# Domain bias of a two-layer expert kernel moved into the second up matmul, and a shorter inverse-root chain on VectorE

## The chip, the cores and the metric

The kernel runs on one core of a Trainium2 chip. The metric is the time of one execution on the device in microseconds; the median of three runs before the change is 346.09 (345.75 to 346.36). One further execution was profiled: it took 345.27 us, and its records span 343.6 us. All rows below are from that one.

## The reference

Two layers on 64 sequences of 64 tokens with 256 features. Each sequence has a domain (16 of them) for the first layer and an expert (8) for the second.

```
# layer 0, per sequence with its domain
hidden = gelu(x @ down_W.T + down_b)                       # 256 -> 64
hidden = hidden @ expert_W[dom].T + expert_b[dom] + domain_emb[dom]
x = layernorm(hidden @ up_W.T + up_b + x) * ln_gamma + ln_beta
# layer 1, per sequence with its expert
h = gelu(x @ Wi[e] + bi[e])                                # 256 -> 1024
r = h @ Wo[e] + bo[e] + x
out = layernorm(r) * gamma[e] + beta[e]
```

A domain outside of 0 to 15 leaves `hidden` without the matrix and its bias, and takes the nearest domain's embedding.

## The kernel before

The program first sorts the sequences by expert, on the chip: one-hot rows, prefix sums by small matmuls, and a table of row numbers and codes (`idx`) in SBUF. The sorted sequences stand in 72 slots, two to a pair, so there are 36 pairs of 128 rows (two sequences of 64 tokens), all of one expert each. All loads of inputs are gathers by that table, issued by SyncE four pairs ahead. The 1 MB weights of an expert are kept in a ring of three places; GpSimd's queue loads them in rounds, one for each new expert (seven rounds after the first expert).

Matmuls are made exact to about float32 by splitting: a value is rounded to the format fp32r ("hi"), the remainder is a second fp32r value ("lo"), and hi x hi, hi x lo and lo x hi are added up in PSUM. For the weights GpSimd computes the remainder with a negation of the hi part over 128x2048 (`negate`, L458) and a DMA that adds the raw weights to it. For activations ScalarE writes hi and VectorE subtracts.

Work is pipelined by turns. In turn t, TensorE, ScalarE and VectorE do for different pairs: the down projection and the domain's matrix of pair t (`ps_l0`; the profile calls it `ps_l`), the up projection and first layer norm of pair t-1, the transposes of its normalised rows `y_sb` and the inner matmuls of pair t-2, the transposes of the inner result and the gelu of pair t-3, the outer matmuls and second layer norm of pair t-4. Turns 0 to 3 fill the pipeline, turns 36 to 39 drain it; turns 4 to 35 run in a hardware loop of eight passes with four turns each. At the head of each pass each engine reads its numbers from `idx` into registers. The order on each engine is written out by hand; semaphores between engines are the only coupling.

What the steps below touch:

- TensorE: L934 to L913 outer matmuls of pair t-4; L947 and L948 the two up matmuls, which read `z_parts` and `z_rows`; L958 the transposes of `y_sb`, which wait for VectorE's write at L830; L967 down projection; L925 transposes of the inner result; L883 to L888 inner matmuls; L987 the domain's matrix.
- ScalarE: `domains_high` (L575) evacuates the domain's result with the sequence's bias into `z_parts` (128 rows, of which the upper 64 become the remainder) and `z_rows` (64 rows); L554 `ht_hi`, L565 the evacuation of the inner matmuls.
- VectorE: `domains_low` (L742) the remainder in `z_parts`; L730 the two halves of `ht_lo`; L791 to L825 the chain of ten linked steps that computes the inverse square roots of both layers' variances, by an integer guess, a cubic step and a Newton step; each waits for the one before. L830 writes `y_sb`, L836 the result `o_sb`. L775 and L780 aggregate the variances of the two layers, L779 is a small step between them.
- GpSimd: from the third round on, it waits before the loads of a round until the ring's place is free, which it knows by a count of `o_sb` writes (L469).

Of the pair's two sequences each has its own bias, a column of `dom_bias` (128 x 72), so ScalarE and VectorE do this step once for each half of 64 columns. `up_b` enters by rows of ones in `z_rows` (33 rows, from row 64) against `up_b` and its remainder in `up_rest`.

Of the kernel before, what the change touches and what calls it, by code (L numbers as in the profile page):

```python
# [45 lines left out]
ZK = A + LOROW + 1  # L46
# [49 lines left out]
def sort_constants():  # L96
# [13 lines left out]
    put("iota_dom", np.arange(NDT) - 1)  # L110
# [11 lines left out]
def bass_adapter_moe(nc, x, x_t, ids, sort_c, small, dom_w, ln_gamma, ln_beta, wi, wo, gamma, beta, out):  # L122
    with ExitStack() as ctx:
# [27 lines left out]
        is_dom = sb("is_dom", [NSEQ, NDT])  # L151
# [60 lines left out]
        by_var = sb("by_var", [P, 2, 2])  # L212
# [16 lines left out]
        ps_dom_hot = ps_yt[0:NDT, 16:16 + NSLOT]  # L229
        ps_dom_bias = ps_ht[:, 0, 0:NSLOT]  # L230
# [373 lines left out]
        def _(dve):  # L604
            links = [0]

            def link(ins):
# [75 lines left out]
            dve.wait_ge(s_small_hi, 3)  # L683
# [1 line left out]
            nc.vector.tensor_tensor(up_rest[A + LOROW:ZK, :], up_rest_raw[A + LOROW:ZK], up_rest[A + LOROW:ZK, :],
# [361 lines left out]
```

## Time and profile before

| engine | busy us | share of the span | instructions |
|---|---|---|---|
| TensorE (matmul) | 305.2 | 89% | 2004 |
| VectorE | 283.5 | 83% | 1020 |
| ScalarE | 229.1 | 67% | 730 |
| GpSimd | 76.4 | 22% | 100 |

| | us |
|---|---|
| profiled execution | 345.27 |
| its span | 343.6 |
| median of the runs | 346.09 |

In the chain of work that ended last, TensorE has 73% of the span, VectorE 10%, "issue" 6%, ScalarE 5%. The busy shares say little by themselves: VectorE's 83% contain steps that were stretched because they stood still, and TensorE's matmuls overlap. The granted TensorE clock is at full speed in the slices of the span up to the last.

Times in rows are from the span's start. A matmul shows as one instruction of some 0.3 to 0.6 us, but starts of matmuls that follow each other are closer.

### The profile page before, as it was taken

The page shows a single profiled execution, that of the slowest core. Times are in us where ns is not written, and L with a number is a line of the kernel's source. Part 1 is how long each engine was busy: PE and PEld are TensorE (multiplying, and loading weights), DVE is VectorE, ACT ScalarE, POOL GpSimd, SP SyncE. Part 2 cuts the span into 40 slices and gives each one's busy share as a digit, 9 for nine tenths or more (in the row PEclk, how much of TensorE's full clock was granted, in tenths as well). Part 3 has the DMA queues.
Part 4 walks back from the last instruction along what each step waited for, and adds up shares of the span by engine and source line. Part 5 has one row for each costly group of instructions (what it writes and reads, how often), then busy time and mean ns, then how long its engine had stood idle before and what let it go on. Part 6 is the DMA issues. An engine that isn't in the chain of part 4 may idle for free.

```text
span 343.6 us, 9646 instructions
## 1 busy us (share of the span) xinstructions
PE 305.2 (89%) x2004; PEld 266.6 (78%) x2005; DVE 283.5 (83%) x1020; ACT 229.1 (67%) x730; POOL 76.4 (22%) x100
## 2 busy tenths in 40 slices
PE   1247999999998998899999999999899999999990
PEld 1136788878877887688788888887788888888880
DVE  3857888898989889978988898888978888888865
ACT  2343777767767777777777777777777777777760
POOL 3022334060533326024501541006300000000000
PEclk9999999999999999999999999999999999999997
DMA  5959995999799799979989997929962222210001
GB/s 137 285 112 348 310 218 146 359 285 209 247 346 242 163 365 312 219 251 277 247 189 296 273 240 170 314 74 278 233 148 66 60 53 53 54 23 21 19 17 31
DMA packets 44574, 66.04 MB, mean 192 GB/s; under 512 B 5712, under 2 KB 36240, under 8 KB 42768
## 3 DMA queue, kind: packets, MB, share of 16 engines
q0 software_dynamic: 16320, 48.24, 53.1%
q1 hardware_dynamic: 27872, 17.31, 20.7%
q10 hardware_dynamic: 368, 0.33, 0.4%
q8 instruction: 5, 0.08, 0.1%
q14 instruction: 9, 0.07, 0.1%
HBM read 46.46 MB, written 4.72 MB: 149 GB/s over the span
## 4 chain that ended last, share of the span: by engine, by line
PE 73%; DVE 10%; issue 6%; ACT 5%; DMA 3%; SPq 0%; DVEq 0%; ACTq 0%
PE ps_wo L908 10%; PE ps_wi L883 8%; PE ps_wo L913 8%; PE ps_wo L909 8%; PE ps_wi L884 8%; PE ps_wi L888 8%; PE ps_ht L925 8%; PE ps_l L967 5%; PE ps_yt L958 3%; PE ps_wo L934 3%; ACT ht_sb L546 3%; PE ps_l L987 2%; DVE by_half L823 2%; DMA xt_sb<-in_x_t 2%; DMA sort_sb<-in_sort_c 1%
## 5 line engine op out<-in xcount | busy, mean ns | idle before, releaser
L546 ACT ACTIVATE ht_sb<-ps_ht,small_sb 128x128 f32<-128x128 f32 x288 | 81.5, 367 | 2.3 <-PE ps_ht L925 1.5
L908 PE MATMUL ps_wo<-wo_sb,ht_hi 128*128 x288 | 75.8, 296 | 0.3
L909 PE MATMUL ps_wo<-wo_sb,ht_hi 128*128 x288 | 72.2, 283 | 0.0
L531 ACT ACTIVATE yt_hi<-ps_yt 128x256 fp32r<-128x256 f32 x36 | 13.8, 385 | 79.3 <-PE ps_yt L958 79.3
L883 PE MATMUL ps_wi<-wi_sb,yt_hi 128*128 x144 | 63.2, 439 | 0.0
L908 PEld LDWEIGHTS ps_wo<-wo_sb,ht_hi 128*128 128x128 f32 x288 | 54.3, 188 | 5.2 <-issue 1.1
L884 PE MATMUL ps_wi<-wi_sb,yt_hi 128*128 x144 | 57.2, 397 | 0.0
L730 DVE TENSOR_TENSOR ht_lo<-ht_sb,ht_hi 128x512 fp32r<-128x512 f32 x72 | 52.7, 731 | 3.6 <-ACT ht_hi L554 2.5
L909 PEld LDWEIGHTS ps_wo<-wo_sb,ht_hi 128*128 128x128 f32 x288 | 54.5, 189 | 0.0
L913 PE MATMUL ps_wo<-wo_sb,ht_lo 128*128 x288 | 46.5, 283 | 1.3 <-DVE ht_lo L730 1.3
L554 ACT ACTIVATE ht_hi<-ht_sb 128x512 fp32r<-128x512 f32 x72 | 46.1, 640 | 0.2
L888 PE MATMUL ps_wi<-wi_sb,yt_lo 128*128 x144 | 44.7, 391 | 0.0
L913 PEld LDWEIGHTS ps_wo<-wo_sb,ht_lo 128*128 128x128 f32 x288 | 39.7, 190 | 1.7 <-DVE ht_lo L730 1.7
L565 ACT ACTIVATE h_sb<-ps_wi 128x512 f32<-128x512 f32 x72 | 39.5, 614 | 0.0
L925 PE MATMUL ps_ht<-small_sb,h_sb 128*128 128x128 f32 x288 | 37.3, 273 | 0.0
L925 PEld LDWEIGHTS ps_ht<-small_sb,h_sb 128*128 128x128 f32 x288 | 32.7, 141 | 0.0
L888 PEld LDWEIGHTS ps_wi<-wi_sb,yt_lo 128*128 128x128 f32 x144 | 27.2, 189 | 6.6
L884 PEld LDWEIGHTS ps_wi<-wi_sb,yt_hi 128*128 128x128 f32 x144 | 27.6, 192 | 3.4
L883 PEld LDWEIGHTS ps_wi<-wi_sb,yt_hi 128*128 128x128 f32 x144 | 27.5, 191 | 3.3 <-issue 0.2
L742 DVE SCALAR_TENSOR_TENSOR z_parts<-ps_l,dom_bias,z_parts 64x64 fp32r<-64x64 f32 x72 | 17.8, 289 | 14.5 <-ACT z_parts L575 13.6
L967 PE MATMUL ps_l<-xt_sb,small_sb 128*128 128x128 f32 x144 | 23.5, 288 | 6.4 <-DMA xt_sb<-in_x_t 6.4
L537 ACT ACTIVATE g_sb<-ps_l,small_sb 64x64 f32<-64x64 f32 x72 | 22.3, 309 | 5.5 <-PE ps_l L967 2.9
(137 smaller groups left out, 519.1 us busy)
## 6 DMA issues: line engine op xcount, KB each, us to landing
wi_raw<-in_wi POOLq DMA_DIRECT2D x8, 1024.0 KB, 5.7
wo_raw<-in_wo POOLq DMA_DIRECT2D x8, 1024.0 KB, 8.6
wi_sb<-in_wi POOLq DMA_DIRECT2D x7, 1024.0 KB, 10.8
wo_sb<-in_wo POOLq DMA_DIRECT2D x7, 1024.0 KB, 14.5
wi_sb<-wi_raw POOLq DMA_DIRECT2D x7, 1024.0 KB, 8.6
wo_sb<-wo_raw POOLq DMA_DIRECT2D x7, 1024.0 KB, 9.5
xt_sb<-in_x_t SPq DMA_DIRECT2D x72, 64.0 KB, 4.6
x_sb<-in_x SPq DMA_DIRECT2D x72, 64.0 KB, 5.0
```

The costliest lines, as they stand in the source:

```text
L546: last = nc.scalar.activation(ht_sb[:, at:at + P], ps_ht[:, n, c * P:c * P + P], ACT.Gelu, bias=bi_sb[:, ds(expert * NIC + (n * CPB + c), 1)])
L554: nc.scalar.activation(ht_hi[:, part], ht_sb[:, part], ACT.Copy).then_inc(s_hthi, 1)
L565: nc.scalar.activation(h_sb[:, n * BANK:n * BANK + BANK], ps_wi[:, n, :], ACT.Copy).then_inc(s_inner, 1)
L730: nc.vector.tensor_tensor(ht_lo[:, part], ht_sb[:, part], ht_hi[:, part], ALU.subtract).then_inc(s_htlo, 1)
L883: mm(o, yt_hi[:, rows], wi_sb[:, ds(at + (c * INNER + n * BANK), BANK)], start=(c == 0), stop=False)
L884: mm(o, yt_hi[:, rows], wi_sb[:, ds(at + (WSZ + c * INNER + n * BANK), BANK)], start=False, stop=False)
L888: last = mm(o, yt_lo[:, c * P:c * P + P], wi_sb[:, ds(at + (c * INNER + n * BANK), BANK)], start=False, stop=(c == NDC - 1))
L908: mm(o, ht_hi[:, c * P:c * P + P], wo_sb[:, ds(wo_at + c * D, D)], start=False, stop=False)
L909: mm(o, ht_hi[:, c * P:c * P + P], wo_sb[:, ds(wo_at + (WSZ + c * D), D)], start=False, stop=False)
L913: last = mm(o, ht_lo[:, c * P:c * P + P], wo_sb[:, ds(wo_at + c * D, D)], start=False, stop=(c == NIC - 1))
L925: last = nc.tensor.transpose(ps_ht[:, n, c * P:c * P + P], h_sb[:, at:at + P], ident)
L967: last = mm(ps_l0[:, 0:P], down_sb[:, c * 2 * A:(c + 1) * 2 * A], xt_sb[:, k, :, c, :], start=(c == 0), stop=(c == NDC - 1))
```

## The change

The bias of a domain (`expert_b` and embedding) is no longer added to the domain's result. It is multiplied through the up projection once, ahead of the turns: `dom_b_sb` (18 domains x 64) is transposed twice by small matmuls into `ps_dom_t`, copied by VectorE into two blocks of columns of `dom_t_sb` whose 65th row is one, and multiplied with `up_rest`'s raw rows (64 rows of `up_W.T`, one of `up_b`). ScalarE rounds the 64 resulting rows into rows 64 to 127 of `up_rest`, and VectorE makes of the last 32 the remainder. In each turn, rows 64 to 127 of `z_rows` are then the one-hot columns of the pair's two sequences (`dom_hot`, now 128 x 72, each domain twice), copied by ScalarE over 64 columns each. The second up matmul adds bias and `up_b` with them. With no bias to add, `z_parts` and `z_rows` are evacuated in one pass each over both sequences, and the remainder is one subtraction.

On VectorE the product with -0.5 is taken into the multiplication by the variance, and the sum with 1.5 into the last one: nine linked steps. The second layer's aggregate moves behind the first layer's scaling step, which takes the place of the small step L779; in the last turns, which have no first layer, the small step stays.

```diff
-ZK = A + LOROW + 1
+ZK = P
-NORM_STEPS = 10
+NORM_STEPS = 9
...
+    dom = np.full(P, -2)
+    dom[A:A + NDT] = dom[A + LOROW:A + LOROW + NDT] = np.arange(NDT) - 1
...
-        is_dom = sb("is_dom", [NSEQ, NDT])
+        is_dom = sb("is_dom", [NSEQ, P])
-        dom_hot = sb("dom_hot", [NDT, NSLOT])
+        dom_hot = sb("dom_hot", [P, NSLOT])
...
# ScalarE, ahead of the turns
-            nc.scalar.activation(up_rest[A:ZK, :], up_rest_raw[A:ZK], ACT.Copy).then_inc(s_small_hi, 1)
             nc.scalar.activation(bo_sb[:], bo_raw, ACT.Copy).then_inc(s_small_hi, 1)
-            nc.scalar.activation(z_rows[A:ZK, :], small_part("one")[A:ZK].to_broadcast([ZK - A, P]),
-                                 ACT.Copy).then_inc(s_small_hi, 1)
-            act.wait_ge(s_dom_bias_mm, 1)
-            nc.scalar.activation(dom_bias[:], ps_dom_bias, ACT.Copy).then_inc(s_dom_bias, 1)
+            act.wait_ge(s_dom_rows_mm, 1)
+            nc.scalar.activation(up_rest[A:P, :], ps_dom_rows[A:P], ACT.Copy).then_inc(s_dom_rows, 1)
...
# ScalarE, in a turn
-                        for tile, n, done in ((z_parts, 2 * A, s_zhi), (z_rows, A, s_z)):
-                            for s in range(2):
-                                rows = slice(SEQ * s, SEQ * s + SEQ)
-                                last = nc.scalar.activation(tile[0:n, rows], ps_l0[0:n, P + SEQ * s:P + SEQ * s + SEQ],
-                                                            ACT.Identity, bias=dom_bias[0:n, ds(pair * 2 + s, 1)])
-                            last.then_inc(done, 1)
+                        nc.scalar.activation(z_parts[:], ps_l0[:, P:2 * P], ACT.Copy).then_inc(s_zhi, 1)
+                        nc.scalar.activation(z_rows[0:A, :], ps_l0[0:A, P:2 * P], ACT.Copy)
+                        nc.scalar.activation(z_rows[A:P, :].rearrange("d (s t) -> d s t", s=2),
+                                             dom_hot[A:P, ds(pair * 2, 2)].unsqueeze(2).to_broadcast([P - A, 2, SEQ]),
+                                             ACT.Copy).then_inc(s_z, 1)
...
# VectorE, ahead of the turns
+            dve.wait_ge(s_dom_t_mm, 1)
+            dve.wait_ge(s_dom_t, 1)
+            nc.vector.tensor_copy(dom_t_sb[0:A, A:P].rearrange("a (h d) -> a h d", h=2)[:, :, 0:NDT],
+                                  ps_dom_t.rearrange("a (h d) -> a h d", h=2)[:, :, 0:NDT]).then_inc(s_dom_t, 1)
...
+            dve.wait_ge(s_dom_rows, 1)
+            nc.vector.tensor_tensor(up_rest[A + LOROW:P, :], ps_dom_rows[A + LOROW:P], up_rest[A + LOROW:P, :],
                                     ALU.subtract)
...
# VectorE, in a turn
-                        for s in range(2):
-                            second = z_parts[A:2 * A, SEQ * s:SEQ * s + SEQ]
-                            last = nc.vector.scalar_tensor_tensor(
-                                second, ps_l0[A:2 * A, P + SEQ * s:P + SEQ * s + SEQ],
-                                dom_bias[A:2 * A, ds(pair * 2 + s, 1)], second, ALU.add, ALU.subtract)
-                        last.then_inc(s_zlo, 1)
+                        nc.vector.tensor_tensor(z_parts[A:2 * A, :], ps_l0[A:2 * A, P:2 * P], z_parts[A:2 * A, :],
+                                                ALU.subtract).then_inc(s_zlo, 1)
...
-                    nc.vector.tensor_tensor(waited_dve[:], zero[:], zero[:], ALU.add)
-                    nc.vector.bn_aggr(mv[:, 0, :], stats[:, 0, :]).then_inc(s_mean1, 1)
                 if has(t, 1):
                     wait(dve, s_mean0, pair)
                     nc.vector.scalar_tensor_tensor(t0[:], r0[:], mv[:, 1, 0:1], ln_g_sb[:], ALU.subtract, ALU.mult)\
                         .then_inc(s_t0, 1)
+                elif has(t, LAG):
+                    nc.vector.tensor_tensor(waited_dve[:], zero[:], zero[:], ALU.add)
+                if has(t, LAG):
+                    nc.vector.bn_aggr(mv[:, 0, :], stats[:, 0, :]).then_inc(s_mean1, 1)
...
-                linked(nc.vector.tensor_tensor(by_var[:, 1, :], square[:, 1, :], var[:], ALU.mult))
+                linked(nc.vector.scalar_tensor_tensor(by_half[:], square[:, 1, :], -0.5, var[:], ALU.mult, ALU.mult))
                 if not drained:
                     low(1)
                 wait_linked()
-                linked(nc.vector.tensor_scalar(by_half[:], by_var[:, 1, :], -0.5, 1.5, ALU.mult, ALU.add))
-                wait_linked()
-                linked(nc.vector.tensor_tensor(guess[:, 2, :], by_half[:], guess[:, 1, :], ALU.mult))
+                linked(nc.vector.scalar_tensor_tensor(guess[:, 2, :], by_half[:], 1.5, guess[:, 1, :],
+                                                      ALU.add, ALU.mult))
...
# TensorE, ahead of the turns
-            mm(ps_dom_bias, dom_b_sb[:], dom_hot[:], start=True, stop=True).then_inc(s_dom_bias_mm, 1)
-            pe.wait_ge(s_dom_bias, 1)
+            for at in (0, LOROW):
+                last = mm(ps_dom_t[:, at:at + NDT], dom_b_sb[:, 0:A], ident[0:NDT, 0:NDT], start=True, stop=True)
+            last.then_inc(s_dom_t_mm, 1)
+            pe.wait_ge(s_dom_t, 2)
+            mm(ps_dom_rows, dom_t_sb[:], small_part("up_rest", A + 1), start=True, stop=True).then_inc(s_dom_rows_mm, 1)
```

Line numbers from the second half of the file on differ by a few between the two kernels. VectorE in a turn, from the cubic step's end to the write of `y_sb` (here in turn 2 of the filling, where `ht_lo` is not yet there), before:

```order
L812 SCALAR_TENSOR_TENSOR guess<-cubic,guess 128x2
L742 SCALAR_TENSOR_TENSOR z_parts<-ps_l,dom_bias,z_parts 64x64
L742 SCALAR_TENSOR_TENSOR z_parts<-ps_l,dom_bias,z_parts 64x64
L817 TENSOR_TENSOR square<-guess 128x2
L819 TENSOR_TENSOR by_var<-square,var 128x2
L823 TENSOR_SCALAR by_half<-by_var 128x2
L825 TENSOR_TENSOR guess<-by_half,guess 128x2
L830 SCALAR_TENSOR_TENSOR y_sb<-t,guess,ln_b_sb 128x256
```

and after:

```order
L814 SCALAR_TENSOR_TENSOR guess<-cubic,guess 128x2
L744 TENSOR_TENSOR z_parts<-ps_l,z_parts 64x128
L819 TENSOR_TENSOR square<-guess 128x2
L821 SCALAR_TENSOR_TENSOR by_half<-square,var 128x2
L825 SCALAR_TENSOR_TENSOR guess<-by_half,guess 128x2
L831 SCALAR_TENSOR_TENSOR y_sb<-t,guess,ln_b_sb 128x256
```

Six steps stand where eight stood; in a turn of the loop the second half of `ht_lo` comes behind L819 before, behind L821 after.

VectorE in a turn of the loop, from the statistics to the variance add (`mv` is mean and variance, `t` the scaled rows), before:

```order
L770 BN_STATS stats<-r 128x6
L775 BN_AGGR mv<-stats 128x2
L779 TENSOR_TENSOR waited_dve<-zero 1x1
L780 BN_AGGR mv<-stats 128x2
L783 SCALAR_TENSOR_TENSOR t<-r,mv,ln_g_sb 128x256
L791 TENSOR_TENSOR var<-mv,eps 128x2
```

and after:

```order
L770 BN_STATS stats<-r 128x6
L775 BN_AGGR mv<-stats 128x2
L781 SCALAR_TENSOR_TENSOR t<-r,mv,ln_g_sb 128x256
L786 BN_AGGR mv<-stats 128x2
L793 TENSOR_TENSOR var<-mv,eps 128x2
```

The scaling moved one place up, and the aggregate that the variance add reads stands right ahead of it.

ScalarE in a turn of the loop, between the last gelu piece and the second `ht_hi` (ISA rows compute addresses), before:

```order
L546 ACTIVATE ht_sb<-ps_ht,small_sb 128x128
L575 ISA
L575 ACTIVATE z_parts<-ps_l,dom_bias 128x64
L575 ISA
L575 ACTIVATE z_parts<-ps_l,dom_bias 128x64
L575 ACTIVATE z_rows<-ps_l,dom_bias 64x64 x2
L554 ACTIVATE ht_hi<-ht_sb 128x512
```

and after:

```order
L546 ACTIVATE ht_sb<-ps_ht,small_sb 128x128
L572 ACTIVATE z_parts<-ps_l 128x128
L573 ACTIVATE z_rows<-ps_l 64x128
L574 ISA
L574 ACTIVATE z_rows<-dom_hot 64x128
L554 ACTIVATE ht_hi<-ht_sb 128x512
```

Three passes of 128 columns stand where four of 64 stood, and the signal that VectorE waits for comes with the first of three instead of the second of four.

## Rows read from the trace of the kernel before

**Rows 1.** Chain of waits, whole span: start us, us, what.
```profile
44.45 0.87 PE ps_ht L925 x8
52.60 0.87 PE ps_ht L925 x8
...
100.17 1.83 DVE guess L825
...
103.46 0.87 PE ps_ht L925 x8
...
107.33 1.23 issue
113.07 0.87 PE ps_ht L925 x8
...
308.21 0.87 PE ps_ht L925 x8
```

**Rows 2.** Waits: who waited for whom, total us, times, longest.
```profile
POOL waited_pool L469 <- DVE o_sb L836: 29.9, 3, 15.8
```

**Rows 3.** Timeline, turn 9 to 10: start us, us, engine, line, what.
```profile
87.72 0.44 DVE L783 SCALAR_TENSOR_TENSOR t<-r,mv,ln_g_sb 128x256 f32<-128x256 f32 x1
88.09 0.14 DVE L791 TENSOR_TENSOR var<-mv,eps 128x2 f32<-128x2 f32 x1
89.71 0.52 ACT L575 ACTIVATE z_parts<-ps_l,dom_bias 128x64 fp32r<-128x64 f32 x2
90.50 0.65 ACT L554 ACTIVATE ht_hi<-ht_sb 128x512 fp32r<-128x512 f32 x1
91.26 0.69 DVE L730 TENSOR_TENSOR ht_lo<-ht_sb,ht_hi 128x512 fp32r<-128x512 f32 x1
92.26 0.48 DVE L830 SCALAR_TENSOR_TENSOR y_sb<-t,guess,ln_b_sb 128x256 f32<-128x256 f32 x1
93.59 0.38 PE L958 MATMUL ps_yt<-small_sb,y_sb 128*128 128x128 f32 x2
```

**Rows 4.** Timeline of VectorE, turn 10 (idle time and its releaser in brackets).
```profile
98.55 0.49 DVE L742 SCALAR_TENSOR_TENSOR z_parts<-ps_l,dom_bias,z_parts 64x64 fp32r<-64x64 f32 x2 [0.60 <-ACT z_parts L575]
99.07 0.16 DVE L817 TENSOR_TENSOR square<-guess 128x2 f32<-128x2 f32 x1
```

**Rows 5.** Timeline of GpSimd: negations of rounds 2, 3 and 6.
```profile
68.64 1.90 POOL L458 TENSOR_SCALAR wi_sb<-wi_sb 128x2048 fp32r<-128x2048 f32 x1 [8.10 <-DMA wi_sb<-in_wi]
...
74.31 2.00 POOL L458 TENSOR_SCALAR wo_sb<-wo_sb 128x2048 fp32r<-128x2048 f32 x1 [2.56 <-DMA wo_sb<-in_wo]
...
100.08 1.91 POOL L458 TENSOR_SCALAR wi_sb<-wi_sb 128x2048 fp32r<-128x2048 f32 x1 [8.12 <-DMA wi_sb<-in_wi]
...
195.55 1.91 POOL L458 TENSOR_SCALAR wi_sb<-wi_sb 128x2048 fp32r<-128x2048 f32 x1 [2.84 <-DMA wi_sb<-in_wi]
```

**Rows 6.** Groups by line: xcount | busy us, mean ns | idle before, releaser.
```profile
L546 ACT ACTIVATE ht_sb<-ps_ht,small_sb 128x128 f32<-128x128 f32 x288 | 81.5, 367 | 2.3 <-PE ps_ht L925 1.5
```

**Rows 7.** Timeline, start and filling turns.
```profile
12.55 1.91 ACT L495 ACTIVATE wi_sb<-wi_raw 128x2048 fp32r<-128x2048 f32 x1
...
13.29 0.18 DVE L681 COPY exp_hot<-ps_wi 40x36 f32<-40x36 f32 x1
...
19.89 2.29 DVE L691 TENSOR_TENSOR wo_sb<-wo_raw,wo_sb 128x2048 fp32r<-128x2048 f32 x1 [2.91 <-ACT wo_sb L495]
...
22.37 0.50 DVE L742 SCALAR_TENSOR_TENSOR z_parts<-ps_l,dom_bias,z_parts 64x64 fp32r<-64x64 f32 x2
...
28.84 0.69 PE L958 MATMUL ps_yt<-small_sb,y_sb 128*128 128x128 f32 x2 [0.58 <-DVE y_sb L830]
...
35.41 0.44 PE L958 MATMUL ps_yt<-small_sb,y_sb 128*128 128x128 f32 x2 [0.81 <-DVE y_sb L830]
```

**Rows 8.** Chain of waits, last turn.
```profile
339.35 0.18 DVE by_half L823
...
339.55 0.17 DVE guess L825
```

More of the change, by code:

```diff
@@ L66 @@
 SORT_COLS, NSORT = columns(("before", NSEQ), ("iota_slot", NSLOT), ("iota_exp", NEXP), ("iota_hot", HOTK),
-                           ("iota_dom", NDT), ("exp_before", NEXP), ("exp_half", NEXP), ("first_exp", 1), ("number", 1),
+                           ("iota_dom", P), ("exp_before", NEXP), ("exp_half", NEXP), ("first_exp", 1), ("number", 1),
                            ("less_nseq", 1), ("ones", NSEQ), ("out_base", NSLOT))
 SMALL_COLS, NSMALL = columns(("ident", P), ("one", 1), ("down", NDC * 2 * A), ("down_b", 1), ("up", D), ("up_rest", D),
-                             ("dom_b", 2 * A), ("dom_emb", 2 * A), ("bi", NEXP * NIC), ("bo", D))
+                             ("dom_b", P), ("dom_emb", P), ("bi", NEXP * NIC), ("bo", D))
 PER_PAIR = 4
@@ L109, in sort_constants @@
     put("iota_hot", hot)
-    put("iota_dom", np.arange(NDT) - 1)
+    put("iota_dom", dom)
     put("exp_before", exps[:, None] < exps, NEXP)
@@ L144, in bass_adapter_moe @@
         dom_b_sb = sb("dom_b_sb", [NDT, 2 * A])
+        dom_t_sb = sb("dom_t_sb", [A + 1, P])
         ids_i = sb("ids_i", [NSEQ, 2], I32)
@@ L211, in bass_adapter_moe @@
         square = sb("square", [P, 2, 2])
-        by_var = sb("by_var", [P, 2, 2])
+        by_var = sb("by_var", [P, 2])
         cubic = sb("cubic", [P, 2])
@@ L228, in bass_adapter_moe @@
         ps_ranks = ps_wi[0:NSEQ, 1, 0:NEXP]
-        ps_dom_hot = ps_yt[0:NDT, 16:16 + NSLOT]
-        ps_dom_bias = ps_ht[:, 0, 0:NSLOT]
+        ps_dom_hot = ps_yt[:, 16:16 + NSLOT]
+        ps_dom_rows, ps_dom_t = ps_ht[:, 0, 0:D], ps_ht[0:A, 0, D:D + 2 * LOROW]
         ps_exp_hot = ps_wi[0:HOTK, 0, 0:NPAIR]
@@ L241, in bass_adapter_moe @@
         ident, down_sb, bi_sb = small_part("ident"), small_part("down"), small_part("bi")
-        up_raw, up_rest_raw, bo_raw = small_part("up", 2 * A), small_part("up_rest", ZK), small_part("bo", HOTK)
+        up_raw, up_rest_raw, bo_raw = small_part("up", 2 * A), small_part("up_rest", A + 1), small_part("bo", HOTK)
         s_ids = sem("s_ids")
@@ L262, in bass_adapter_moe @@
         s_hot = sem("s_hot")
-        s_dom_bias_mm = sem("s_dom_bias_mm")
-        s_dom_bias = sem("s_dom_bias")
+        s_dom_t_mm = sem("s_dom_t_mm")
+        s_dom_t = sem("s_dom_t")
+        s_dom_rows_mm = sem("s_dom_rows_mm")
+        s_dom_rows = sem("s_dom_rows")
         s_small_hi = sem("s_small_hi")
@@ L657, in _ @@
             nc.vector.tensor_tensor(cols[:, 3:4], code[:], last_code[:], ALU.subtract).then_inc(s_code, 1)
-            nc.vector.tensor_copy(dom_hot[:], ps_dom_hot)
+            nc.vector.tensor_copy(dom_hot[:], ps_dom_hot).then_inc(s_dom_hot, 1)
             dve.wait_ge(s_small, 16)
@@ L661, in _ @@
                                     ALU.add).then_inc(s_dom_hot, 1)
+            nc.vector.memset(dom_t_sb[:], 1.0).then_inc(s_dom_t, 1)
             dve.wait_ge(s_rows, 2)
@@ L681, in _ @@
             nc.vector.tensor_copy(exp_hot[:], ps_exp_hot).then_inc(s_hot, 1)
[L683 removed]
+            dve.wait_ge(s_dom_t_mm, 1)
+            dve.wait_ge(s_dom_t, 1)
+            nc.vector.tensor_copy(dom_t_sb[0:A, A:P].rearrange("a (h d) -> a h d", h=2)[:, :, 0:NDT],
+                                  ps_dom_t.rearrange("a (h d) -> a h d", h=2)[:, :, 0:NDT]).then_inc(s_dom_t, 1)
+            dve.wait_ge(s_small_hi, 2)
             nc.vector.tensor_tensor(up_rest[0:A, :], up_rest_raw[0:A], up_hi[0:A, :], ALU.subtract)
[L685 removed]
+            dve.wait_ge(s_dom_rows, 1)
+            nc.vector.tensor_tensor(up_rest[A + LOROW:P, :], ps_dom_rows[A + LOROW:P], up_rest[A + LOROW:P, :],
                                     ALU.subtract)
@@ L804, in step @@
                 wait_linked()
-                linked(nc.vector.tensor_tensor(by_var[:, 0, :], square[:, 0, :], var[:], ALU.mult))
+                linked(nc.vector.tensor_tensor(by_var[:], square[:, 0, :], var[:], ALU.mult))
                 if not drained:
@@ L808, in step @@
                 wait_linked()
-                linked(nc.vector.scalar_tensor_tensor(cubic[:], by_var[:, 0, :], -10.0 / 3.0 * ROOT_GUESS ** 2,
-                                                      by_var[:, 0, :], ALU.add, ALU.mult))
+                linked(nc.vector.scalar_tensor_tensor(cubic[:], by_var[:], -10.0 / 3.0 * ROOT_GUESS ** 2,
+                                                      by_var[:], ALU.add, ALU.mult))
                 wait_linked()
@@ L869, in _ @@
             indices(ps_out_rows, 2)
-            pe.wait_ge(s_dom_hot, 1)
-            mm(ps_dom_bias, dom_b_sb[:], dom_hot[:], start=True, stop=True).then_inc(s_dom_bias_mm, 1)
-            pe.wait_ge(s_dom_bias, 1)
+            pe.wait_ge(s_dom_hot, 2)
+            pe.wait_ge(s_small, 16)
+            for at in (0, LOROW):
[3 more added lines that the diff above has]
+            mm(ps_dom_rows, dom_t_sb[:], small_part("up_rest", A + 1), start=True, stop=True).then_inc(s_dom_rows_mm, 1)
             pe.wait_ge(s_small, 16)
@@ L942, in step @@
                         pe.wait_ge(s_small_split, 1)
-                        pe.wait_ge(s_small_hi, 4)
+                        pe.wait_ge(s_small_hi, 2)
                     wait(pe, s_zlo, pair)
```

3 lines of the change are left out of this document (removed).

## The prediction

> **What bounds the kernel now.** I read the chain of waits first. From the transposes of turn 4 (44.45) to those of turn 35 (308.21) it is nearly all TensorE, and an undisturbed turn is 8.15 us (44.45 to 52.60) [rows 1]. 31 such turns are 252.7 us; the trace has 263.8, so 11.1 us are lost in the steady part. They have two faces. In some turns the chain leaves TensorE, goes through VectorE and comes back by the write of `y_sb`: a step that normally takes 0.17 us [rows 8] lasts 1.83 there, the write follows it, and the transposes come late [rows 1]. In others it stops on "issue" ahead of the first matmul behind the loop's head, 1.23 us at 107.33, in a turn of 9.61 us (103.46 to 113.07), so 1.46 over; there are three alike and one small one of 0.3 [rows 1]. That makes about 4.8 us at loop heads, and 6.3 us in six turns in which TensorE waits for `y_sb`.
>
> Then the GpSimd timeline, to see what stretches VectorE. The stretched step at 100.17 lies inside a GpSimd negation of a weight buffer, 100.08 for 1.91 us [rows 5]. There are 14 of these, two in each of seven weight rounds. A VectorE step with its inputs in SBUF that comes up while one runs ends when it ends. In an undisturbed turn `y_sb` is written from 92.26 to 92.74 and TensorE asks for it at 93.59 [rows 3]: 0.85 us of cover. A negation of 1.9 across the end of the chain costs at most 1.9 - 0.85 = 1.05, as the six turns show on average. So what VectorE saves is worth nothing in an undisturbed turn; it deepens the cover.
>
> The list of waits says which rounds are tied to VectorE: GpSimd waited three times for an `o_sb` write [rows 2]. In those three rounds the negation follows the turn at a fixed distance. The others follow DMAs.
>
> **The change part by part.** *The domain step.* VectorE's two steps of 64x64 take 0.49 us together, wait 0.60 for ScalarE's two in that turn, and from the first to the next step, 98.55 to 99.07, is 0.52 [rows 4]. One step of 64x128 replaces them. The trace has none of that shape: at least half the old pair (0.25), at most all of it with its gap (0.52). I take 0.32, near the lower end, since a part of each instruction of the pair does not depend on its columns: 0.20 saved. ScalarE's pair (0.52 from start to end [rows 3]) becomes one pass of 128x128, for which the row of that shape has 367 ns [rows 6]: the signal is 0.15 earlier. Behind it two `z_rows` passes stand where two stood, so ScalarE's next step, `ht_hi` L554 (90.50 to 91.15), hardly moves; I take 0.06 earlier, with bounds of 0.3 earlier and 0.1 later.
>
> *The normalisation.* by_half takes in a product, so the chain is one linked step shorter: by the last two, 339.35 to 339.55, 0.20 us [rows 8]. Two of the three steps concerned stood behind the second `ht_lo` subtraction (L730, 91.26), which now has one behind it.
>
> *The moved aggregate.* waited_dve goes, and the second aggregate stands between L783 (87.72) and the variance add (88.09) [rows 3], with the add waiting on it. At a linked step of 0.2 the add comes 0.14 later, not earlier. It is covered: in most turns VectorE then waits for ScalarE, 0.60 at 98.55 [rows 4]. Without the cover it takes 0.14 of the 0.3 below.
>
> *The sum in a steady turn.* Up to 99.07 the chain is 0.35 earlier, but L730 started at 91.26, just behind ScalarE's 91.15 [rows 3], so that gain is kept to about 0.1 there. Behind it 0.20 more: `y_sb` is 0.3 earlier (0.15 to 0.55), the cover is 1.15, and the worst meeting costs 0.75. TensorE's own turn stays: the second up matmul has 128 rows of contraction for 97, in the same 256 columns.
>
> *The three tied rounds.* `o_sb` is 0.3 earlier too, so the negation is, and the step stretched to its end is followed by one linked step less: 0.3 + 0.2, three times, 1.5 us.
>
> *The other stalls.* Three turns, with the deeper cover alone 0.3 each: 0.9 us. Their meetings are drawn anew, since TensorE runs 1.1 us ahead of the DMAs (below): bounds are all three gone (3.5 us) and a second stall of that size.
>
> *Loop heads.* Nothing is removed; 0, with 3 us less and 1.5 more as bounds, as they too move against the DMAs.
>
> *Start.* New are two small matmuls, a copy, a matmul of 256 columns and a 64x256 evacuation ahead of ScalarE's first weight pass, with a larger one-hot ahead of the indices. That pass starts at 12.55; now it stands behind VectorE's index work, whose last step starts at 13.29 [rows 7], and then a copy, a matmul and an evacuation, an estimated 1.5 us by other steps of the size: some 2.5 us of delay. For the indices, an estimated 0.4 at most. Both end in a gap: VectorE is busy with the other weight until 22.18 (19.89 for 2.29), which waits for its own DMA, and its first domain step starts at 22.37 behind it [rows 7]. So 0; without that cover 0.4. From there the filling turns are one chain: 0.20 in the first; 0.15 + 0.20 + 0.20 in the second, whose `y_sb` TensorE awaits at 28.84 (idle 0.58); as much again in the third (35.41, idle 0.81), of which TensorE's own work lets about 0.35 through [rows 7]. Sum 1.1 (0.6 to 1.3).
>
> *End.* The last two turns are VectorE's alone, one linked step less in each: 0.4 [rows 8].
>
> 1.1 + 0.4 + 1.5 + 0.9 = 3.9 us. The profiled execution took 345.27, so 341.4; the median of the runs, which is what is compared, lies 0.8 above it at 346.09: **342.2 us**.
>
> A rule on the meetings: the Trainium skill (SBUF — State Buffer, Who interferes with whom) has GpSimd and VectorE share one port pair, and a VectorE instruction with two SBUF inputs stands still while a GpSimd instruction that reads SBUF runs; the first to issue has it. By that rule, which the stretched step agrees with (1.83 for 0.17) [rows 1, 8], fewer VectorE steps do not make fewer meetings; it speaks for the first rival.
>
> **The rivals.** *The meetings move onto the chain's end elsewhere, and only start and end are gained.* For it: the second round's pair. Its first negation ends at 70.54, its second starts at 74.31 [rows 5]; a variance add held to 70.54 leads `y_sb` by 4.17 less 0.3 [rows 3], so the write is due at about 74.4 or later, inside the second. Against it: the tied rounds don't depend on such luck. Price: 6.3 us of stalls as before, gain 1.5: **344.6 us**.
>
> *The cover suffices nearly everywhere.* At 0.55 of gain instead of 0.3, or with the floating rounds in the middle of the turn, where PSUM reads and statistics run through. Stalls of 1.5 remain, and a loop head goes with its stall: 1.5 + 4.8 + 1.5 = 7.8 less, **338.3 us**. Against it: the tied rounds keep their place in the turn; the one at 195.55 [rows 5] is of these.
>
> *Slower.* One mechanism: both negations of a round fall into one turn's chain, the first holding the step behind z, the second the write of `y_sb`. Their starts are 5.67 us apart in the second round [rows 5], less than a turn; such a turn costs about 2 x 1.9 - 1.15 = 2.6 at most. It decides from 7.8 us of stalls on (the 6.3 of before and the 1.5 gained at start and end). Three such turns in full (7.8) and the tied rounds at 0.4 each (1.3, with rounding) are 9.1, so 1.3 slower: **347.4 us**. For it: the shift of 1.1; against it: the later rounds are tied.
>
> *The change does not shorten the chain*: ScalarE's second `ht_hi` comes later because its new 64x128 pass is dear, and the linked step saved is eaten. Then only the end and half the start: 345.2 us.
>
> **How the numbers follow.** Forecast 342.2 (own range 340.3 to 344): 0.56. First rival 0.18, second 0.16, the fourth 0.05, the slower one 0.05. The range of 338.6 to 345.1 leaves out half of the second rival, the slower one and half of the fourth. About 0.2% (0.7 us, below 345.4 or above 346.8) is what a measurement can tell here from no change: faster 0.90, same 0.06, slower 0.04.
>
> **What would show it.** The 64x128 step at about 0.3; `y_sb` written some 1.15 ahead of TensorE's transposes in undisturbed turns, which stay at 8.15; turn 3 about 1.1 earlier; the last two turns 0.2 shorter each; in the tied rounds waits for `y_sb` near 0.4 instead of 0.9. Wrong if ScalarE's `ht_hi` comes later than before, if the first matmul on `xt_sb` is late by more than 0.5, or if the stalls for `y_sb` sum to over 6 us.

## The result: 344.62 us, 0.5% faster, where 342.2 was forecast

The changed kernel took 344.62 us (median of 7 executions, 343.34 to 344.80), the kernel before 346.36 beside it. The ratio is 0.9945 [0.9924, 0.9966]. Forecast were 3.9 us less; 1.7 came. The profiled executions took 345.27 before and 344.62 after, with spans of 343.6 and 342.8, so between the two traces there are only 0.8 us to account for. Medians are of all executions and ratios of the undisturbed ones alone; the profile of one kernel below, the normalisation with eight pieces, fell into a disturbed execution and is not read.

Each turn's length, from the transposes of its `ps_ht` to the next, less an undisturbed turn's (8.145 us), gives the balance of the two traces:

| | forecast, us | traces, us |
|---|---|---|
| start, to the transposes of turn 3 (36.14 before, 34.24 after) | 1.1 gained | 1.9 gained, 0.3 of it ahead of the first matmul on `xt_sb`, whose start differs between executions (18.33 here, 19.59 in the repeat below) |
| three tied rounds (turns 18, 22, 27) | 1.5 gained | 0.9 gained |
| three other stalls (turns 8, 11, 15) | 0.9 gained | 0.3 lost |
| loop heads (turns 12, 16, 20, 24, 28) | 0 | 2.0 lost |
| end, from the transposes of turn 35 | 0.4 gained | 0.4 gained |

An undisturbed turn, in the timeline of the changed kernel (start us, us, engine, line, what), for [rows 3]:
```profile
86.71 0.16 DVE L793 TENSOR_TENSOR var<-mv,eps 128x2 f32<-128x2 f32 x1
...
88.87 0.29 DVE L744 TENSOR_TENSOR z_parts<-ps_l,z_parts 64x128 fp32r<-64x128 f32 x1
...
89.34 0.63 ACT L554 ACTIVATE ht_hi<-ht_sb 128x512 fp32r<-128x512 f32 x1
...
90.00 0.69 DVE L734 TENSOR_TENSOR ht_lo<-ht_sb,ht_hi 128x512 fp32r<-128x512 f32 x1 [0.45 <-ACT ht_hi L554]
...
90.80 0.49 DVE L831 SCALAR_TENSOR_TENSOR y_sb<-t,guess,ln_b_sb 128x256 f32<-128x256 f32 x1
...
92.46 0.38 PE L963 MATMUL ps_yt<-small_sb,y_sb 128*128 128x128 f32 x2
```
The write of `y_sb` starts 1.66 ahead of TensorE's transposes, 1.33 before; over all undisturbed turns the median difference is 0.28. VectorE now stands 0.45 before its second `ht_lo`, since ScalarE's `ht_hi` has not moved. The turn itself is as long as before.

The chain of waits of the changed kernel (start us, us, what), for [rows 1]:
```profile
73.74 2.19 DVE y_sb L831
...
98.96 2.15 DVE y_sb L831
102.05 0.87 PE ps_ht L930 x8
...
105.93 1.49 issue
109.15 0.69 PE ps_wo L918 x4
111.97 0.83 PE ps_wo L918 x4
113.46 0.87 PE ps_ht L930 x8
115.26 0.45 PE ps_wi L893 x2
116.87 0.46 PE ps_wi L893 x2
118.80 0.48 PE ps_wo L918 x4
...
172.89 0.48 PE ps_wo L918 x4
```
The stall has moved from `guess` to the write of `y_sb` itself, and at 73.74 there is one in the second round. The turn from 102.05 to 113.46 lasts 11.41: "issue" is 1.49, and then four `ps_wo` matmuls take 0.69 and 0.83 where they take 0.48 elsewhere. The granted clock of that stretch, from the windows (start:end us, length, busy us and count of each engine, clock, DMA):
```profile
105.90:107.40 1.50, 0.03 (x1) 0.02 (x1) 1.43 (x5) 1.46 (x5) 1.14 (x2) 1.00 1.17 246
107.40:108.90 1.50, 1.38 (x9) 1.20 (x10) 1.37 (x7) 0.46 (x1) 0.00 (x0) 1.00 0.92 197
108.90:112.60 3.70, 3.70 (x20) 3.70 (x20) 1.64 (x5) 0.00 (x0) 0.09 (x1) 0.54 1.03 226
112.60:117.00 4.40, 4.40 (x30) 3.87 (x28) 3.81 (x14) 3.85 (x14) 0.29 (x2) 1.00 0.73 172
```
0.54 is close to the lower of TensorE's two levels, 1.2 of 2.4 GHz, for 3.7 us, behind idle times of 0.39 (for `y_sb`, at 101.16) and 1.49. In the kernel before they were 0.68 and 1.23, and the clock stayed full. This turn lost 3.27 us (1.46 before); 1.5 of it are the clock's, since from the first `ht_lo` matmul to the transposes of `y_sb` it took 3.63 us (108.99 to 112.62) for 2.15 (110.09 to 112.24).

Waits of the changed kernel (total us, times, longest):
```profile
POOL waited_pool L473 <- DVE o_sb L837: 29.5, 3, 15.3
...
PEld ps_wo L939 <- issue: 16.9, 35, 1.9
...
DVE ht_lo L734 <- ACT ht_hi L554: 10.6, 24, 0.9
...
PE ps_wo L939 <- issue: 4.2, 4, 1.5
...
PE ps_yt L963 <- DVE y_sb L831: 3.0, 6, 1.3
```
Three rounds are still tied to VectorE [rows 2]. TensorE's matmuls wait six times for `y_sb`, two of them in the filling turns; turn 15 is not among them, as shown further below. "issue" ahead of the `bo_sb` matmul stands for weight loads and for matmuls.

### The profile page after: what moved, and what is told of

It is laid out like the page before. It is cut to its first block, busy times and chain, and to the rows that moved or that the text cites. A ratio compares the mean times of both kernels' runs of the same rounds, so it can differ in the third digit from the quotient of the medians.

```text
span 342.8 us, 9432 instructions
## 1 busy us (share of the span) xinstructions
PE 308.0 (90%) x2008; PEld 269.3 (79%) x2009; DVE 276.0 (81%) x914; ACT 226.3 (66%) x692; POOL 77.1 (22%) x100
## 4 chain that ended last, share of the span: by engine, by line
PE 74%; DVE 11%; issue 6%; ACT 5%; DMA 3%; SPq 0%; ACTq 0%; DVEq 0%
PE ps_wo L913 10%; PE ps_wo L918 9%; PE ps_wo L914 8%; PE ps_wi L888 8%; PE ps_wi L889 8%; PE ps_wi L893 8%; PE ps_ht L930 8%; PE ps_l L972 5%; PE ps_wo L939 3%; PE ps_yt L963 3%; ACT ht_sb L546 2%; PE ps_l L992 2%; DMA xt_sb<-in_x_t 2%; DVE y_sb L831 2%; DVE guess L825 1%
## 5 line engine op out<-in xcount | busy, mean ns | idle before, releaser
L913 PE MATMUL ps_wo<-wo_sb,ht_hi 128*128 x288 | 76.8, 298 | 0.3
L914 PE MATMUL ps_wo<-wo_sb,ht_hi 128*128 x288 | 73.1, 286 | 0.0
L913 PEld LDWEIGHTS ps_wo<-wo_sb,ht_hi 128*128 128x128 f32 x288 | 55.0, 191 | 5.3 <-issue 1.1
L914 PEld LDWEIGHTS ps_wo<-wo_sb,ht_hi 128*128 128x128 f32 x288 | 55.1, 191 | 0.0
L554 ACT ACTIVATE ht_hi<-ht_sb 128x512 fp32r<-128x512 f32 x72 | 45.4, 630 | 1.0
L565 ACT ACTIVATE h_sb<-ps_wi 128x512 f32<-128x512 f32 x72 | 38.6, 586 | 0.0
L755 DVE TENSOR_TENSOR r<-ps_wo,y_sb 128x256 f32<-128x256 f32 x36 | 15.2, 423 | 18.6 <-PE ps_wo L918 18.4
```

Of the source, the lines that this page charges most:

```text
L554: nc.scalar.activation(ht_hi[:, part], ht_sb[:, part], ACT.Copy).then_inc(s_hthi, 1)
L565: nc.scalar.activation(h_sb[:, n * BANK:n * BANK + BANK], ps_wi[:, n, :], ACT.Copy).then_inc(s_inner, 1)
L913: mm(o, ht_hi[:, c * P:c * P + P], wo_sb[:, ds(wo_at + c * D, D)], start=False, stop=False)
L914: mm(o, ht_hi[:, c * P:c * P + P], wo_sb[:, ds(wo_at + (WSZ + c * D), D)], start=False, stop=False)
```

## Experiments

**Theory:** what is left are meetings of VectorE's chain with a whole negation; their number and depth decide. **Rivals:** the stalls are the chain's own length; the change has a cost of its own (the domain part, the moved aggregate); the loop heads are what went wrong. "Lost" below is the time from the transposes of turn 3 to those of turn 35 less 32 turns of 8.145. A "load" is TensorE's register load at the loop's head, from the trace's own record of it (the views show only the idle time, "issue" ahead of the `bo_sb` matmul behind it); it takes 0.82 to 1.11 where it is short.

| kernel | median us | ratio to before | lost us | loads over 1.15 us |
|---|---|---|---|---|
| before | 346.4 | 1 | 11.3 | 5 |
| changed | 344.62 | 0.9945 [0.9924, 0.9966] | 12.8 | 5 |
| changed, once more | 343.95 | 0.9926 [0.9892, 0.9961] | 9.5 | 5 |
| changed, short negations | 345.09 | 0.9964 [0.9926, 1.0001] | 5.1 | 5 |
| before, short negations | 343.75 | 0.9931 [0.9894, 0.9968] | 4.0 | 7 |
| normalisation alone | 343.78 | 0.9950 [0.9912, 0.9987] | 8.7 | 5 |
| domain part alone | 345.73 | 0.9978 [0.9940, 1.0016] | 12.2 | 5 |
| changed, old aggregate | 343.63 | 0.9904 [0.9871, 0.9938] | 11.5 | 5 |
| changed, 8 pieces | 335.26 | 0.9667 [0.9587, 0.9747] | 1.7 | 0 |
| before, 8 pieces | 343.45 | 0.9931 [0.9888, 0.9973] | 7.9 | 4 |
| changed, 4 pieces | 339.38 | 0.9744 [0.9638, 0.9851] | 7.3 | 4 |
| normalisation, 8 pieces | 340.26 | 0.9789 [0.9692, 0.9886] | not read | not read |
| changed, 16 columns accumulated | 338.87 | 0.9758 [0.9673, 0.9843] | 6.4 | 0 |
| changed, copy for accumulation | 336.86 | 0.9726 [0.9644, 0.9808] | 3.5 | 1 |

### Short negations, in the changed kernel and in the one before

```diff
-  nc.gpsimd.tensor_scalar(place(tile, r, 1), place(tile, r, 0).bitcast(F32), -1.0, 1.0,
+  nc.gpsimd.tensor_scalar(place(tile, r, 1)[:, 0:16], place(tile, r, 0).bitcast(F32)[:, 0:16], -1.0, 1.0,
...
+  for tile in (wi_sb, wo_sb):          # GpSimd, at the start
+      for r in (1, 2):
+          nc.gpsimd.memset(place(tile, r, 1).bitcast(F32), 0.0).then_inc(s_cleared, 1)
```
This leaves out the negation of 2032 columns of each half.

> The changed kernel, with GpSimd's negation cut from 2048 to 16 columns, so the weights' remainders are wrong in all later rounds; loads, sums by DMA and waits stay (four clearings of the buffers at the start are added). Theory (the stalls for y_sb are meetings with the negations, and VectorE's savings only deepen a cover): all stalls for y_sb go, 5.7 us in the trace of the changed kernel; loop heads stay near 4.8 to 5; 337.5 to 339.5. Rival (VectorE's chain is too long by itself): stalls of 0.3 or more stay in most of the six turns, over 342.

> The kernel before with the same cut of the negation (the same remainders wrong). Theory: 6.3 us of stalls go, 339.5 to 340.5; the difference to the changed kernel with the same cut is then only start and end (1.6 to 1.9 and 0.4), 1.8 to 2.4 us, and no steady turn is shorter. Rival (VectorE's shorter chain shortens turns): a difference of 4 or more.

Every stall at the turns 11, 15, 18, 22 and 27 was gone in both, and the steady part shorter by 7.7 and 7.2 us (12.8 to 5.1, 11.3 to 4.0). What is lost then stands at loop heads, but for 1.15 in turn 9 of the changed kernel. So those stalls are meetings with negations, in both kernels; that much of the theory is shown. The totals missed their ranges, and the changed kernel came out slower than the other, not faster: my four clearings put the start back, and the transposes of turn 3 came at 41.48 and 41.05 for 34.24 and 36.14. The totals tell nothing here.

### One part alone

The normalisation's part is `NORM_STEPS` 9 with `by_half` and the last `guess` of the diff; the domain part is all the rest but the moved aggregate.

> The kernel before with nine linked steps of the inverse root instead of ten, nothing else. Theory: y_sb 0.2 earlier in a steady turn; start 0.4 (two filling turns), end 0.4, the three tied rounds 0.2 each: 1.4 less than before, 344.5 to 345. Rival (the part behind the second ht_lo is hidden): 0.4 at the end only, 345.7.

> The changed kernel with ten linked steps and the old place of the aggregate: the domain part alone. Theory: start 1.1 to 1.3 earlier, end unchanged, y_sb in a steady turn under 0.1 earlier, since ScalarE's second ht_hi does not move; 344.7 to 345.2. Rival (the domain part carries the steady gain): y_sb 0.2 or more earlier, 343.5.

The whole gain at the end (31.92 from turn 35 to the last output; 32.28 before, 32.33 with the domain part alone) belongs to the normalisation. In an undisturbed turn `y_sb` starts 0.20 earlier with it, and 0.07 with the domain part alone, as the two theories had it. In the tied rounds it gained 0.20 to 0.32, the domain part 0.08 to 0.15. Its time was as good as the whole change's, and better than I expected. The domain part alone missed its range, and the interval of its ratio contains 1. Its 12.2 us lost contain one loop head of 3.03 with a fallen clock, in another turn (16) than the changed kernel's. At the start, from the first matmul on `xt_sb` to turn 3, neither part gives what the whole gives: 17.64 and 16.84, for 17.50 before and 15.90 changed. The domain part's 0.66 falls short of the 1.1 to 1.3 expected, and I can't divide the whole's gain between the two.

### The aggregate in its old place, and the changed kernel once more

```diff
   wait(dve, s_stats1, pair - LAG + 1)
+  nc.vector.tensor_tensor(waited_dve[:], zero[:], zero[:], ALU.add)
+  nc.vector.bn_aggr(mv[:, 0, :], stats[:, 0, :]).then_inc(s_mean1, 1)
```
(and out of the place behind `t0`)

> The changed kernel with the second aggregate and its waiting step back in their old place ahead of the t0 step. If the moved aggregate costs something that the cover does not hide (variance add 0.09 later in the trace), this is faster by 0.1 to 0.3 per stalled turn, 0.5 to 1.5 us in all; if it is covered or a gain, as I took it, the same within 1 us of the changed kernel (343.5 to 345.5), with y_sb at the same phase of the turn within 0.1.

> The changed kernel itself once more, to see what belongs to the kernel and what to one execution. Theory: 343.5 to 345 again; stalls for y_sb at the turns 8, 11, 15, 18, 22, 27 again, since these rounds are fixed by the kernel (0.6 in the tied ones); the fall of the granted clock by the loop head of turn 12 (some 1.8 us lost) need not return, or stands at another loop head. Rival (the fall belongs to this kernel): it stands at turn 12 again with the same loss.

The variance add came 0.2 earlier with the old place, and z's step at the same 3.90 of the turn (3.91 in the repeat): with the old place it waits 0.21 there for ScalarE. The moved aggregate is covered, as the prediction had it; 343.63 and 343.95 are the same. The repeat shows how much belongs to one execution: no stall in the turns 11 and 15, 1.04 in turn 9 for the 1.71 in turn 8, and the fallen clock stood in turn 16 (3.30 us lost), not 12. The tied rounds at 22 and 27 lost 0.58 and 0.62 again, that at 18 nothing; so the rounds are less fixed than I took them to be. The loop heads lost 6.8 again, and 6.6 with the old aggregate, where the clock did not fall, for 4.8 before and with the normalisation alone: the larger loss there comes back with the changed kernel, and it does not need the fallen clock.

### Negations in pieces

```diff
-  nc.gpsimd.tensor_scalar(place(tile, r, 1), place(tile, r, 0).bitcast(F32), -1.0, 1.0,
-                          ALU.mult, ALU.mult).then_inc(s_negated, 1)
+  for c in range(8):
+      part = slice(c * WSZ // 8, (c + 1) * WSZ // 8)
+      last = nc.gpsimd.tensor_scalar(place(tile, r, 1)[:, part], place(tile, r, 0).bitcast(F32)[:, part],
+                                     -1.0, 1.0, ALU.mult, ALU.mult)
+  last.then_inc(s_negated, 1)
```


> The changed kernel with each GpSimd negation of 2048 columns cut into eight of 256, nothing cleared, so that the start keeps its place. Theory (the stalls for y_sb left in the changed kernel, 5.7 us by their turns, are VectorE steps held for one whole negation of 1.9 to 2.4 us, and so is what was missed of the forecast): a step is now held for one piece of about 0.24 us, y_sb's write is late by less than its cover of 1.15, the stalls fall to 0 to 1.5 us and the time to 339 to 341.5. Rival A (each of some ten VectorE steps in the chain meets a piece of its own, so the holds add up to as much): the stalls stay at 4.5 to 7, the time within 1 us of 344.6. Rival B (eight starts on GpSimd make a negation so much longer that the weights come later): loop heads grow, 346 or more.

> The kernel before with the same eight pieces. Theory: its stalls of 6.3 us fall as well, to 0 to 2.5 (its cover is 0.28 us smaller), so 341 to 343.5, and what is left between it and the changed kernel in pieces is start, end and little else: 1.6 to 2.3 us. Rival A: 345.5 to 347.

335.26 us: 3.3% under the kernel before, and below the range. Timeline of this kernel, two meetings:
```profile
106.94 3.47 POOL L464 TENSOR_SCALAR wo_sb<-wo_sb 128x256 fp32r<-128x256 f32 x8
...
107.09 0.41 DVE L828 SCALAR_TENSOR_TENSOR guess<-by_half,guess 128x2 f32<-128x2 f32 x1
...
107.54 0.60 DVE L834 SCALAR_TENSOR_TENSOR y_sb<-t,guess,ln_b_sb 128x256 f32<-128x256 f32 x1
...
233.24 3.08 POOL L464 TENSOR_SCALAR wo_sb<-wo_sb 128x256 fp32r<-128x256 f32 x8
...
233.32 3.28 DVE L799 SCALAR_TENSOR_TENSOR t<-r,mv,gamma_sb 128x256 f32<-128x256 f32 x1
```
At 107 us VectorE slips in between the pieces: `guess` and `y_sb` take 0.26 and 0.11 longer, where a whole negation held `y_sb` for 2.14. At 233 us it does not: a step of three SBUF operands stood through all eight pieces, longer than a whole negation takes; the turn lost 1.4, the one loss of size in this kernel. But the kernel before gained only 2.9 us from the same edit, and lost 7.9 us still; the two kernels in pieces differ by 8.2 us, where I had expected 1.6 to 2.3. So pieces alone are not the answer: the changed kernel has no long load at a loop head, the kernel before has four. Two more runs for that:

> The changed kernel with four pieces of 512 columns. Theory: a VectorE step is held for 0.5 us at most and y_sb is late by less than its cover of 1.15 unless two are held, so the time is that with eight pieces within 2 us (334 to 338), and below 340 in any case. Rival (what made the eight pieces good is where the loop heads fall, by luck of that kernel): 340 to 344.

> The kernel before with the normalisation's part of the change alone (one linked step fewer) and negations of eight pieces. Theory (with the negation in pieces a stall for y_sb is decided by some tenths of cover, and a turn without stalls keeps TensorE ahead of the accumulating DMAs at the loop heads): the 0.2 of cover take away most stalls that the kernel before in pieces had (7.9 us lost in the steady part), so 2 to 6 us lost and 337.5 to 342. Rival (the domain part makes the difference): 342.5 to 344.5.

Four pieces: no stall but 0.76 in one turn, and four loads of 2.6 to 2.7 us with 6.1 us lost at the heads. The rival's half of the truth: what set the eight pieces apart from the four is the loop heads. The normalisation with eight pieces lies between, as the theory had it; where its time went is not read.

### What holds the load at the loop's head

```diff
-  pool.dma_start(place(wi_sb, r, 1), wi_raw[:], accum_op=ALU.add).then_inc(s_wi_sum, 16)
+  pool.dma_start(place(wi_sb, r, 1)[:, 0:16], wi_raw[:, 0:16], accum_op=ALU.add).then_inc(s_wi_sum, 16)
```
(and `wo` alike; in the second kernel all columns, without `accum_op`)

> The changed kernel with the accumulating DMAs that add the raw weights to their negations (two in each weight round, 1 MB each) cut to 16 of 2048 columns: the low halves of seven experts' weights then stay wrong. Theory (TensorE's register load behind the loop's head, on which it idles as 'issue' ahead of the matmul on bo_sb, is held while such a DMA is in flight: all over 1.1 us in the traces so far began between 1.1 and 9.4 us behind its issue): every load takes 0.8 to 1.1, the loop heads lose under 1.5 us in all (6.8 before), the stalls for y_sb stay or move, and the time is 337 to 341. Rival (it is the weight loads from HBM, or the negations, that hold it): loads of 1.5 us and more stay where a round is under way, and the heads lose over 3 us.

> The same two DMAs with all their columns, as a plain copy in place of an accumulation: the low halves then hold the raw weights, which is wrong. Theory A (it is the traffic from SBUF to SBUF that holds the load, not the adding): loads of 2 to 3 us stay and loop heads lose 3 to 7 us if they fall into the copies, time within 2 us of 344. Theory B (it is the adding): all loads 0.8 to 1.1, heads under 1.5, 338 to 341. A copy that lands in under 6 us where the accumulation took 8 to 10 would show that the adding is what is slow.

Waits for "issue" at the loop head (total us, times, longest), first with 16 columns accumulated,
```profile
PEld ps_wo L939 <- issue: 12.7, 35, 0.5
```
then with a copy:
```profile
PEld ps_wo L939 <- issue: 12.6, 35, 0.4
```
The longest was 1.9 in the changed kernel, and matmuls no longer wait there at all. DMA issues (KB, median us from issue to landing), the changed kernel's,
```profile
wi_sb<-wi_raw POOLq DMA_DIRECT2D x7, 1024.0 KB, 8.8
wo_sb<-wo_raw POOLq DMA_DIRECT2D x7, 1024.0 KB, 9.5
```
and the copies:
```profile
wi_sb<-wi_raw POOLq DMA_DIRECT2D x7, 1024.0 KB, 6.0
wo_sb<-wo_raw POOLq DMA_DIRECT2D x7, 1024.0 KB, 5.0
```
With 16 columns no load at a loop head took over 0.84, the loop heads lost 0.2 us, and the stalls for `y_sb` stayed (0.68 in each tied round; the rest of its 6.4 us stands in the turns 8, 10 and 13, where a negation held `o_sb`, `ht_lo` and `by_half` for 1.9 to 2.3). That is the theory, with its time. Four of its loads began while weights came from HBM, two during a negation, and took 0.82 to 0.84, which goes against the rival.

The copies do not show that it is the adding, as theory B has it, and their 336.86 lies below both theories. One load of TensorE that began behind a copy in flight took 1.32 and one 1.03, where loads as far behind an accumulation took 2.5 to 2.9 (one 1.87). But ScalarE, too, loads its registers behind the loop's head: in the same trace three of its loads, which began 0.7 to 1.6 behind a copy in flight, took 2.35, 2.57 and 2.64, for 0.90 to 0.99 at the other heads. So a plain copy holds a load as well. What the copies did for TensorE is at least that they were gone sooner, and eight of its ten loads met none; whether adding holds a load longer stays open.

In the eleven other traces that are read, 50 loads took over 1.15, and each began 1.0 to 8.8 us behind the issue of an accumulation that had not landed; no shorter load did. The Trainium skill (SBUF — State Buffer, Who interferes with whom) has DMAs on ports of their own, apart from the engines'. The traces agree for the matmuls, which kept their pace during accumulations (four in 0.48 at 172.89, with one in flight). What stands is the load ahead of them.

So two losses stand side by side in the changed kernel, and each can be taken away by itself: the stalls with four pieces (339.4), the heads without accumulations (338.9); with eight pieces both are gone (335.3) but for the one turn at 233 us.

## Why the prediction was wrong, step by step

*Right as steps.* z's step of 64x128 takes 0.295 (0.32 taken). `y_sb` is 0.28 earlier (0.3), undisturbed turns stay, the end gives 0.38 (0.4), the moved aggregate and the later `wi` pass of ScalarE (15.28 for 12.55) are hidden. At the start the sum was too small: `y_sb` no longer keeps TensorE long in the second and third filling turns,
```profile
27.70 0.69 PE L963 MATMUL ps_yt<-small_sb,y_sb 128*128 128x128 f32 x2 [0.19 <-DVE y_sb L831]
...
33.52 0.44 PE L963 MATMUL ps_yt<-small_sb,y_sb 128*128 128x128 f32 x2 [0.17 <-DVE y_sb L831]
```
for idle times of 0.58 and 0.81 [rows 7]. The gain to turn 3 is 1.6 for 1.1, without the 0.3 by which the first matmul came earlier; "TensorE's own work lets 0.35 through" was the step: it let through some 0.75.

*The tied rounds: 0.3 for 0.5 each.* The step that failed is "`o_sb` is 0.3 earlier too, so the negation is, and the step stretched to its end". The tied round of turn 18, first the kernel before, then the changed one:
```profile
161.78 0.69 DVE L730 TENSOR_TENSOR ht_lo<-ht_sb,ht_hi 128x512 fp32r<-128x512 f32 x1
...
162.22 2.04 POOL L458 TENSOR_SCALAR wi_sb<-wi_sb 128x2048 fp32r<-128x2048 f32 x1 [3.17 <-DMA wi_sb<-in_wi]
...
162.39 1.89 DVE L823 TENSOR_SCALAR by_half<-by_var 128x2 f32<-128x2 f32 x1
```
```profile
161.94 0.69 DVE L734 TENSOR_TENSOR ht_lo<-ht_sb,ht_hi 128x512 fp32r<-128x512 f32 x1 [0.45 <-ACT ht_hi L554]
...
161.97 2.44 POOL L462 TENSOR_SCALAR wi_sb<-wi_sb 128x2048 fp32r<-128x2048 f32 x1 [2.96 <-DMA wi_sb<-in_wi]
...
162.54 1.87 DVE L825 SCALAR_TENSOR_TENSOR guess<-by_half,guess 128x2 f32<-128x2 f32 x1
```
The negation did start 0.47 earlier in its turn (5.08 for 5.55 behind the `ps_ht` transposes), but now almost with `ht_lo`, which had issued first and held it up: it lasted 2.44 for 2.04, and its end came only 0.07 earlier in the turn (7.52 for 7.59), which is what `ht_lo` moved. The rest, 0.2, is the linked step. It is the same in turn 27, where the negation began 0.27 earlier and ended 0.07 earlier; in both turns of both kernels it ended 2.47 to 2.48 behind the start of `ht_lo`, whenever it had begun itself. In turn 22 the negation began ahead of `ht_lo` in both kernels, only 0.11 earlier after the change, and held `ht_lo` itself. I had priced the hold on VectorE and not the one on GpSimd, and the 0.6 of `ht_lo`, kept by ScalarE, thus bounds the end of both.

*The other stalls: 0.3 lost for 0.9 gained.* The step "with the deeper cover alone 0.3 each" held at turn 11 (0.28). At turn 15 the cover ahead of `y_sb` was never the price. TensorE waited there for `ht_lo` before the change and for `z_parts` after it, and the turn gained 0.1. First the kernel before, then the changed one:
```profile
135.01 1.49 DVE L817 TENSOR_TENSOR square<-guess 128x2 f32<-128x2 f32 x1
...
137.38 0.73 PE L913 MATMUL ps_wo<-wo_sb,ht_lo 128*128 x4 [0.89 <-DVE ht_lo L730]
```
```profile
134.49 1.89 POOL L462 TENSOR_SCALAR wo_sb<-wo_sb 128x2048 fp32r<-128x2048 f32 x1 [1.05 <-DMA wo_sb<-in_wo]
...
134.57 1.82 DVE L814 SCALAR_TENSOR_TENSOR guess<-cubic,guess 128x2 f32<-128x2 f32 x1
...
136.77 0.39 PE L952 MATMUL ps_up<-up_hi,z_parts 128*128 128x256 f32 x1 [1.19 <-DVE z_parts L744]
```
In turn 22 of the kernel before, too, TensorE waited for `ht_lo` (0.38), so only four of the "six turns in which TensorE waits for `y_sb`" were that. At turn 8 the first rival's meeting came about at the place that it named: the second round's second negation began at 73.76, 0.02 behind `y_sb`, which took 2.18:
```profile
73.74 2.18 DVE L831 SCALAR_TENSOR_TENSOR y_sb<-t,guess,ln_b_sb 128x256 f32<-128x256 f32 x1
73.76 1.89 POOL L462 TENSOR_SCALAR wo_sb<-wo_sb 128x2048 fp32r<-128x2048 f32 x1 [2.03 <-DMA wo_sb<-in_wo]
```
I gave this 0.18, for a whole rival; it should have been a term with its own chance in the sum, since turn 8 didn't depend on what the other turns do. In the repeat these three turns lost nothing and turn 9 lost 1.04, so 0.3 lost is one execution's figure; that meetings decide it is what is shown.

*The loop heads: 2.0 lost for 0.* The step that failed is "nothing is removed; 0": I took these as unmoved, with 1.5 more as the bound, without asking what holds them. The runs show it: the load, and accumulations in flight (6.8 lost with them, 0.2 with 16 columns accumulated). The five long loads took 10.9 us together in the one trace of the kernel before, and 11.8, 11.7 (the repeat) and 12.8 (old aggregate) in the changed one; that this is where its loop heads fall in the accumulations is likely, but not shown. 1.5 of the 2.0 in this trace are the fallen clock, which stood at turn 16 in the repeat and with the domain part alone, and nowhere in the kernel before or with four pieces, whose longest idle time there was 1.6. What makes it fall in one execution and not in another is open.

The time came out at the first rival's 344.6 by luck, by another sum than its own: the tied rounds did gain, the heads lost.

## What to carry to other kernels

A chain that is shortened beside an engine whose passes make its steps stand still is worth what its end moves, and that end can be fixed by who issued first, not by who is late: work out both orders. What "issue" idles for at a loop's head is worth an experiment before it is set to zero; here the two losses of about 6 us each were over three times what the change brought. Cutting GpSimd's pass into pieces brought 9.4 us in the changed kernel with eight pieces, 5.2 with four, and 2.9 in the kernel before: what it is worth hangs on where the loop heads then fall.

## What the hardware showed that I had not expected

- A register load of TensorE takes 0.82 us, and 1.2 to 2.9 while an accumulating DMA of 1 MB from SBUF to SBUF is in flight; that DMA lands in 8.8 to 9.5 us, a plain copy of the same bytes in 5.0 to 6.0. Loads of ScalarE, 0.9 by themselves, took 2.35 to 2.64 behind such a copy.
- The hold works both ways: a GpSimd negation of 1.90 lasted 2.44 where VectorE's `ht_lo` had issued 0.03 ahead. The starts alone don't tell the order at such distances: at 73.76 a negation began 0.02 behind `y_sb`, lasted its usual 1.89, and `y_sb` stood for it.
- Eight GpSimd instructions in a row can keep VectorE out as one would (3.28 us for a step that takes 0.48), where at 107 us of the same trace it got in between them.
- The granted clock averaged 0.54 over 3.7 us behind an idle time of 1.49, and stayed at 1.00 behind one of 1.6 in another kernel.
